# The end of the first graph attention in a two-layer graph transformer: bias on node rows, aggregation by tile, queries scaled on ScalarE, residual on transposed rows

### What is the reference?

```python
# graph part: two graph attentions (GAT), the first with 8 heads of 64
x_new = gat(x, W1, a_src1, a_dst1) + b1        # softmax over incoming edges, weighted sum of h = x @ W1
x_new = elu(layer_norm(x_new) * g1 + beta1)
x = x + x_new                                  # the second graph attention reads this
x_new = gat(x, W2, a_src2, a_dst2) + b2
out_graph = x + elu(layer_norm(x_new) * g2 + beta2)
# attention part, from the same rows
q, k, v = split(x_in @ W_qkv)
q = softmax(q, axis=-1)                        # over the 64 features of each head
k = softmax(k, axis=2)                         # over the nodes
out_attn = ((q @ (k.T @ v)) @ W_out) + b_out
```

### Which lines change?

- `b1` is added to the node rows `hx` (DVE, out of PSUM, 128x512 for each tile) instead of to the divided sums (four 128x256 additions). ACT no longer copies `hx`. Two of the four DVE passes that split `v1` move behind the split of the maxima.
- DVE takes the second tile's query maximum and does both query shifts behind the last two edge-weight groups instead of ahead of them.
- PE aggregates tile 0 with all heads, then tile 1.
- The queries are scaled on ACT: 16 operations of 128x64, each with its own scale column, instead of two DVE passes over 128x512.
- ACT once adds 1 to `beta1` early in the kernel, so rows carry y + 1; the exponential takes a bias of -1. ELU(y) + 1 is then one pass, `max(min(exp(y), 1), y + 1)`, called `grown`. PE transposes `grown`, and the residual is added while the transposed rows are taken out of PSUM, both tiles on DVE (before: one on ACT, one on DVE).
- The order on PE behind the key transposes is new, and the context product is cut in two halves around the node terms.
- The row-wise residual needs one more DVE pass over 128x1024 later (`mixed + xn`).

```diff
 # ScalarE
+            nc.scalar.activation(row["beta1"], row["beta1"], ACT.Identity, bias=ones[:, 0:1]).then_inc(beta_ready, 1)
...
-            hx_part(0)
...
-            hx_part(1)
+            act.wait_ge(hx_full, 2)
...
             mix_q(1)
             mix_v(1, (5, 4), (0,))
+            def scaled_q(t):
+                act.wait_ge(q_inverse, 1)
+                for h in range(H):
+                    part = q[:, t, h * HD:(h + 1) * HD]
+                    ins = nc.scalar.activation(part, part, ACT.Copy, scale=qsum[:, t, h:h + 1])
+                ins.then_inc(q_ready, 1)
+            scaled_q(0)
+            scaled_q(1)
             elu(0, (0,))
             mix_v(1, (5, 4), (1,))
-            for t in range(T):
-                act.wait_ge(ek_full, 2 + t + 1)
-                copy(ek[:, t, :], bank[2 + t][:, :]).then_inc(ek_ready, 1)
+            ek_part(0)
             elu(0, (1,))
+            ek_part(1)
...
-            xT_part(3, 0)
...
+            alT_part(1, 7)
             act.wait_ge(ctx_full, 2)
...
-            alT_part(1, 7)
 # VectorE
-            for c in range(C):
+            for t in range(T):
+                dve.wait_ge(hx_full, t + 1)
+                V.tensor_tensor(hx[:, t, :, 0:HD], bank[2 + t][:, :].rearrange("p (h n) -> p h n", h=H),
+                                row["b1"].rearrange("p (h n) -> p h n", h=H), ALU.add).then_inc(hx_ready, 1)
+            for c in (0, 1):
                 weight_low(Weight("v1"), c, c, 8 + c + 1)
...
+            for c in (2, 3):
+                weight_low(Weight("v1"), c, c, 8 + c + 1)
...
-            q_shift(1, (2, 3))
+            q_max(1, (2, 3), (0,))
             edge_weights(2)
             edge_weights(3)
+            q_max(1, (2, 3), (1,))
+            q_shift(1, (2, 3))
...
-                settle()
-                go(V.tensor_tensor(g_a[:, t, cols], g_a[:, t, cols], row["b1"][:, cols], ALU.add))
+            def growth(t):
+                dve.wait_ge(elu_exp, t + 1)
+                V.scalar_tensor_tensor(grown[:, t, :], g_b[:, t, :], 1.0, g_a[:, t, :], ALU.min, ALU.max)\
+                    .then_inc(xn_ready, 1)
+            def xT_grown(t, b):
+                cols = slice(t * P, (t + 1) * P)
+                dve.wait_ge(xT_full, T * 3 + t + 1)
+                dve.wait_ge(*xT_read[3])
+                V.scalar_tensor_tensor(xT[:, :, cols], bank[b][:, :].rearrange("p (c n) -> p c n", c=C), -1.0,
+                                       xT[:, :, cols], ALU.add, ALU.add).then_inc(xT_ready[t], 1)
-            q_norm(1)
+            q_sum(1, 0)
             divided(0, 0)
+            q_sum(1, 1)
+            settle()
+            V.reciprocal(qsum[:, :, :], qsum[:, :, :]).then_inc(q_inverse, 1)
+            divided(1, 0)
+            settle()
+            variance(4, 0, g_a[:, 0, :])
             divided(0, 1)
...
+            divided(1, 1)
+            settle()
             variance(4, 1, g_a[:, 1, :])
+            growth(0)
             centred(0, 1)
-            dve.wait_ge(xn_less_one, 1)
-            positive(0, x1g, 0)
             normal(0, 1)
-            negative(0, x1g, 0).then_inc(xn_ready, 1)
-            positive(0, x1g, 1)
-            negative(0, x1g, 1).then_inc(xn_ready, 1)
-            xT_part(3, 1)
+            xT_grown(0, 0)
+            growth(1)
+            xT_grown(1, 1)
             alT_part(1, 7)
...
-            go(V.scalar_tensor_tensor(mixed[:, :, :], x1g[:, :, :], -1.0, xa[:, :, :], ALU.add, ALU.add))
+            go(V.scalar_tensor_tensor(mixed[:, :, :], grown[:, :, :], -2.0, xa[:, :, :], ALU.add, ALU.add))
             rows_ready(1)
             settle()
+            go(V.tensor_tensor(mixed[:, :, :], mixed[:, :, :], xn[:, :, :], ALU.add))
 # TensorE
-            aggregate(0)
-            aggregate(1)
+            for t in range(T):
+                for u in range(2):
+                    aggregate(t, u)
             rows_split("v1", bank[4][:, :], 1).then_inc(v_full, 1)
             pe.wait_ge(q_shifted, 4)
             ek_made(1, (2, 3))
+            pe.wait_ge(y_ready, 2)
+            attention_weights(1, 7, 2).then_inc(wa_full, 1)
+            xT_made(3, grown, (0, 1), (0,))
             pe.wait_ge(q_ready, 4)
             pe.wait_ge(v_ready, 4)
             qT_made((4, 5))
+            xT_made(3, grown, (0, 1), (1,))
             pe.wait_ge(ek_ready, 4)
-            context(3)
-            pe.wait_ge(y_ready, 2)
-            attention_weights(1, 7, 2).then_inc(wa_full, 1)
-            xT_made(3, x1g, (0, 1))
+            context(3, (0, 1))
             pe.wait_ge(wa_ready, 3)
             node_rows(1, 7, 3)
+            context(3, (2, 3))
             gat2 = Weight("gat2")
             weights_in(gat2)
             pe.wait_ge(qT_ready, 2 + C)
             pe.wait_ge(ctx_ready, 4)
             mm(bank[5][:, :], xT_at(0, 0), gat2.at(0), start=True, stop=False)
```

More of the change, by code:

```diff
@@ L113, in gps_two_layers @@
         minus_half = sb("minus_half", [P, T])
+        minus_one = sb("minus_one", [P, 1])
         edges = sb("edges", [P, 2, ET])
@@ L155, in gps_two_layers @@
         g_b = diffused
-        x1g = xn
+        grown = g_b
         A2 = 2 * H + 2
@@ L233, in gps_two_layers @@
         kinv_ready, sign_loaded = sem("kinv_ready"), sem("sign_loaded")
-        xn_less_one, sum_full = sem("xn_less_one"), sem("sum_full")
+        beta_ready, q_inverse, sum_full = sem("beta_ready"), sem("q_inverse"), sem("sum_full")
         w_high, w_low = sem("w_high"), sem("w_low")
@@ L308, in _ @@
             then(nc.gpsimd.memset(minus_half[:, :], -0.5))
+            then(nc.gpsimd.memset(minus_one[:, :], -1.0))
             then(nc.gpsimd.memset(ident[:, :], 0.0))
@@ L338, in _ @@
             roots(3)
-            pool.wait_ge(xT_full, 6)
-            nc.gpsimd.tensor_scalar(xn[:, :, :], xn[:, :, :], -1.0, None, ALU.add).then_inc(xn_less_one, 1)
             roots(4)
@@ L393, in elu @@
                     act.wait_ge(y_ready, T * g + t + 1)
-                    nc.scalar.activation(g_b[:, t, :], g_a[:, t, :], ACT.Exp).then_inc(elu_exp, 1)
+                    if g:
+                        nc.scalar.activation(g_b[:, t, :], g_a[:, t, :], ACT.Exp).then_inc(elu_exp, 1)
+                    else:
+                        nc.scalar.activation(g_b[:, t, :], g_a[:, t, :], ACT.Exp, bias=minus_one[:, 0:1])\
+                            .then_inc(elu_exp, 1)
             def diffuse(i, banks):
@@ L457, in _ @@
                 nc.scalar.activation(hid[:, m, :], half(m // 2, m % 2), ACT.Relu).then_inc(up_ready, 1)
-            def hx_part(t):
-                act.wait_ge(hx_full, t + 1)
-                copy(hx[:, t, :, 0:HD], bank[2 + t][:, :].rearrange("p (h n) -> p h n", h=H)).then_inc(hx_ready, 1)
             def alT_part(g, b):
@@ L490, in _ @@
                 weight_high(Weight("q1"), c, 4 + c)
+            act.wait_ge(small_in, SMALLS)
+            act.wait_ge(consts, 2)
+            nc.scalar.activation(row["beta1"], row["beta1"], ACT.Identity, bias=ones[:, 0:1]).then_inc(beta_ready, 1)
             act.wait_ge(wa_full, 2)
@@ L518, in _, with ek_part @@
             mix_v(1, (5, 4), (0,))
+            def scaled_q(t):
[4 more added lines that the diff above has]
+                ins.then_inc(q_ready, 1)
+            def ek_part(t):
+                act.wait_ge(ek_full, 2 + t + 1)
+                copy(ek[:, t, :], bank[2 + t][:, :]).then_inc(ek_ready, 1)
+            scaled_q(0)
+            scaled_q(1)
             elu(0, (0,))
             mix_v(1, (5, 4), (1,))
-            for t in range(T):
-                act.wait_ge(ek_full, 2 + t + 1)
-                copy(ek[:, t, :], bank[2 + t][:, :]).then_inc(ek_ready, 1)
+            ek_part(0)
             elu(0, (1,))
+            ek_part(1)
             act.wait_ge(wa_full, 3)
             copy(wa[:, 2, 2 * H:A2], bank[7][:, 2 * A2 + 2 * H:3 * A2]).then_inc(wa_ready, 1)
-            xT_part(3, 0)
             act.wait_ge(kinv_ready, 1)
@@ L628, in bc, with q_max, q_sum, q_norm @@
                 return a.unsqueeze(len(a.shape)).broadcast_to(shape)
-            def q_shift(L, banks):
[L631 to L636, removed]
+            def q_max(L, banks, tiles=range(T)):
+                for t in tiles:
+                    dve.wait_ge(q_full, 2 * L + t + 1)
+                    go(V.tensor_reduce(qmax[:, t, :], bank[banks[t]][:, :].rearrange("p (h n) -> p h n", h=H),
+                                       AX.X, ALU.max))
+            def q_shift(L, banks):
                 for t in range(T):
                     settle(T - 1 - t)
-                    V.tensor_tensor(q[:, t, :].rearrange("p (h n) -> p h n", h=H), src(t),
+                    V.tensor_tensor(q[:, t, :].rearrange("p (h n) -> p h n", h=H),
+                                    bank[banks[t]][:, :].rearrange("p (h n) -> p h n", h=H),
                                     bc(qmax[:, t, :], [P, H, HD]), ALU.subtract).then_inc(q_shifted, 1)
-            def q_norm(L):
```

(62 more changed lines are left out.)

### What does the profiler show before the change?

One profiled execution on the slowest core, in us unless ns is written; L12 is line 12 of the kernel. 1 busy time (PEld: TensorE's weight loads), 2 busy tenths in 40 slices (PEclk: granted clock), 3 DMA queues, 4 the chain that ended last, 5 costly groups with the idle time before them and its releaser, 6 DMA issues.

```text
span 212.9 us, 2978 instructions
## 1 busy us (share of the span) xinstructions
PE 204.5 (96%) x1034; PEld 145.0 (68%) x1034; DVE 151.2 (71%) x433; ACT 70.0 (33%) x162; POOL 21.1 (10%) x36
## 2 busy tenths in 40 slices
PE   6999999999999999999999999999888999999994
PEld 4786465577577999874476888789684464588741
DVE  3799999978899662169365967989973688946302
ACT  2712866234220102145021158970155302104200
POOL 3860010000111100000024000000110002110000
PEclk9999999999999999999999999999999999999999
DMA  5999799945032230019000000000009200000002
GB/s 164 336 388 390 231 419 414 407 193 190 8 108 93 61 136 0 3 53 323 18 0 3 2 0 0 3 0 0 0 5 291 101 0 0 2 3 0 0 0 99
DMA packets 8957, 23.65 MB, mean 111 GB/s; under 512 B 2408, under 2 KB 2408, under 8 KB 8944
## 3 DMA queue, kind: packets, MB, share of 16 engines
q1 hardware_dynamic: 8656, 23.42, 30.5%
q10 hardware_dynamic: 288, 0.07, 0.1%
HBM read 22.95 MB, written 0.52 MB: 110 GB/s over the span
## 4 chain that ended last, share of the span: by engine, by line
PE 81%; DVE 15%; issue 2%; POOL 0%; ACT 0%; POOLq 0%; DVEq 0%
PE bank L1224 11%; PE bank L1316 10%; PE bank L1328 10%; PE bank L1198 9%; PE bank L1273 7%; PE bank L1372 6%; PE bank L1235 3%; PE bank L1279 3%; DVE ring L817 3%; PE bank L1386 3%; PE bank L1280 2%; PE bank L1340 2%; PE bank L1212 2%; DVE ring L820 2%; PE bank L1342 2%; PE bank L1341 2%
## 5 line engine op out<-in xcount | busy, mean ns | idle before, releaser
L1224 PE MATMUL bank<-raw,xT 128*128 128x512 f32 x56 | 25.0, 595 | 0.0
L316 POOL TENSOR_TENSOR rstd<-veps,minus_half 128x1 f32<-128x1 f32 x14 | 8.5, 609 | 151.3 <-DVE veps L590 128.5
L1316 PE MATMUL bank<-xT,raw 128*128 128x256 f32 x96 | 22.6, 385 | 0.0
L1372 PE MATMUL bank<-iota_bf 128*128 128x256 bf16 x134 | 20.1, 302 | 1.7 <-DVE iota_bf L793 1.7
L1328 PE MATMUL bank<-raw,ring 128*128 128x512 f32 x48 | 21.2, 594 | 0.0
L817 DVE TENSOR_SCALAR ring<-iota_bf,edges,radix 128x128 bf16<-128x128 bf16 x64 | 19.5, 340 | 0.0
L1316 PEld LDWEIGHTS bank<-xT,raw 128*128 128x128 f32 x96 | 17.6, 190 | 2.4
L1372 PEld LDWEIGHTS bank<-iota_bf 128*128 128x128 bf16 x134 | 14.6, 113 | 5.6 <-DVE iota_bf L793 1.7
L1224 PEld LDWEIGHTS bank<-raw,xT 128*128 128x128 f32 x56 | 10.2, 190 | 11.1 <-issue 11.0
L1328 PEld LDWEIGHTS bank<-raw,ring 128*128 128x128 f32 x48 | 9.0, 190 | 10.5 <-issue 10.4
L411 ACT ACTIVATE ring<-iota_bf,turn 128x256 bf16<-128x256 bf16 x32 | 13.3, 498 | 5.0 <-DVE turn L802 3.1
(11 more groups left out here) (267 smaller groups left out, 382.8 us busy)
## 6 DMA issues: line engine op xcount, KB each, us to landing
raw<-in_up SPq DMA_DIRECT2D x6, 512.0 KB, 9.3
raw<-in_down SPq DMA_DIRECT2D x6, 512.0 KB, 13.9
raw<-in_k SPq DMA_DIRECT2D x4, 512.0 KB, 5.8
raw<-in_q SPq DMA_DIRECT2D x4, 512.0 KB, 6.5
raw<-in_v SPq DMA_DIRECT2D x4, 512.0 KB, 7.5
raw<-in_out SPq DMA_DIRECT2D x4, 512.0 KB, 6.4
raw<-in_gat SPq DMA_DIRECT2D x4, 512.0 KB, 8.9
raw<-in_gnn SPq DMA_DIRECT2D x2, 512.0 KB, 11.1
```

The costliest lines, as they stand in the source:

```text
L1224: ins = mm(bank[banks[t]][:, :], xT_at(c, t), w.at(c), start=c == 0, stop=c == C - 1)
L1316: ins = mm(half(m // 2, m % 2), w.at(c, m * P, (m + 1) * P), xT_at(c), start=c == 0, stop=c == C - 1)
L1372: mm(half(b, 0), iota_bf[:, 0:P], iota_bf[:, :], start=True, stop=True)
```

### How long did it take before?

| | before |
|---|---|
| device time, median of 3 runs (lowest to highest) | 214.72 us (214.42 to 215.92) |
| span of the profiled execution | 212.9 us |
| PE busy | 204.5 us (96%) |
| DVE busy | 151.2 us (71%) |
| ACT busy | 70.0 us (33%) |
| PE busy from 149 to 154 us | 4.50 of 5.00 us |
| PE busy from 154 to 158 us | 3.03 of 4.00 us |
| PE busy from 158 to 163 us | 4.13 of 5.00 us |
| PE busy from 163 to 185 us | 22.00 of 22.00 us |

### What was predicted before the run?

PE was taken as the bound, with 2.33 us of idle time limiting the gain. Idle time of 2.1 us gains 0.2 us, the added DVE pass is absorbed to within 0.1 us: 214.5 us, range 213.3 to 215.7 us.

### Did it help?

The edit cost 0.59% of the run time.

The changed kernel took 216.13 us (median of 11 executions, 214.31 to 217.55) against 214.72 us of the kernel before (214.2 to 215.94, 11 executions): a ratio of 1.0059, with a 95% interval of 1.0032 to 1.0086. The median lies above the predicted range of 213.3 to 215.7 us. The ratios in this document leave out the executions that count as slow, over some 1.5% above the fastest of their kernel (one of the changed kernel's here, three in the third experiment), while the medians and counts hold all. A ratio is also not simply the quotient of the two medians.

A forecast was written before the change was run, and what follows sets the result against it.

The forecast's parts named there:

- PE is the limit and its idle time bounds the gain: From 143 us to the second attention's start PE idles only 2.33 us, 1.1% of the time, which bounds the gain.
- The three new waits of PE: Ahead of weight product, second tile's transposes and second attention's first product: about 0.65, 0.55 and 0.9 us idle.
- the old 2.33: PE's idle time before the change, 143 us to second attention: 1.46 us for v, 0.87 us for transposed rows.
- The sum is 2.1 us of idle time instead of 2.33 us, so 0.2 us gained.: PE up to the second attention: three waits total 2.1 us against two totalling 2.33 us, gaining 0.2 us.
- The bias additions on the node rows: On DVE, in a stretch where PE is always busy; claimed to cost nothing.
- The extra DVE pass over 128x1024: Costs 1.22 us, absorbed to within 0.1 us by 1.3 us of DVE idle in two later waits for PE.
- The way to slower that was named: Sixteen small ACT operations delay exponential, copies and query transposes, third wait stays: 217.0 us; slower by over 1%, chance 0.07.

The follow-up runs named there:

- the third experiment: The changed kernel with the context product whole again ahead of the node terms on PE, ACT's order left as changed; 215.97 us against 214.78 us, ratio 1.002.

### Why was the prediction wrong?

The main cause of the outcome: the change makes a third wait of PE, 0.96 us for the block-diagonal copy of the context product on ACT, and behind it the chip grants TensorE's clock at half for a stretch that costs 1.55 us, in many executions. Executions in which the clock stayed up (undisturbed ones, below) took 214.3 to 214.7 us, no more than before (214.1 to 215.2 us). With eight throwaway products in that wait, the path unchanged, the kernel took 214.77 us against 214.78 us before and none of ten executions had two stretches, against seven of 21 of the changed kernel. With the wait removed, by the old order of the context product on PE and of its copies on ACT, it took 214.04 us against 215.72 us of the kernel before beside it, ratio 0.994 (0.9906 to 0.9975), and again no execution had two stretches.

- **That PE is the limit and its idle time bounds the gain, as its work stays the same.** Right in the main: the undisturbed executions moved by no more than tenths, and when the wait was removed they gained 1.1 us. But PE's work did not quite stay the same, as the next point shows.
- **The three new waits of PE: for the normalised rows, for the second tile's grown rows, for the block-diagonal copy.** Forecast about 0.65, 0.55 and 0.9 us, measured 0.41, 0.51 and 0.96 us, so 1.88 us of idle time instead of the old 2.33. The 0.45 us between them did not reach the end: the stage, from the first product behind the aggregation to the second attention's first product, took 12.7 us before and after. Much of it went into the cuts themselves: the context product in two pieces of 1.06 and 1.16 us was one of 2.03 us before, the transposes of 0.63 and 0.66 us one of 1.07 us, together 0.41 us more.
- **"The sum is 2.1 us of idle time instead of 2.33 us, so 0.2 us gained."** This is the step that failed. It priced an idle microsecond of PE at one microsecond, whichever place it stands in, and took the granted clock of the one profile before, 1.00 everywhere, as given. In the changed kernel the clock fell some 2.6 us after the new wait of 0.96 us had ended, behind a stretch in which PE was busy for 4.04 of 5.00 us (160 to 165 us; before 4.50 of 5.00 us). The runs put 0.74 more stretches of 1.5 us on an execution, 1.1 us, in place of the 0.2 us gained. Why this wait brings a stretch, and the old ones of 1.46 and 0.87 us never a second one in 55 executions, is not shown: the old 0.87 us stood ahead of the same products with two-column and two-row operands.
- **The bias additions on the node rows fall where PE is always busy, and cost nothing.** Right: PE was busy for 10.00 of 10.00 us from 120 to 130 and from 130 to 140 us, before and after.
- **The extra DVE pass over 128x1024, 1.22 us, is absorbed in DVE's waits for PE.** Right, 5.46 us against 5.47 us from the weighted sum's start to the second statistics.
- **The way to slower that was named: the sixteen small ACT operations hold back the exponential.** It did not come. They took 3.93 us and ended 0.21 us before the exponential could start. Times of 217.3 to 217.6 us do occur, but by two stretches at half clock; that they lie near the 217.0 us named is luck.
- **The range.** Its upper end was 215.7 us. The three times of before held one of 215.92 us beside 214.42 and 214.72 us. By its time that was an execution with one stretch at half clock, as 22 of 55 were; read as such it would have said that this kernel's clock does not always stay up. The forecast gave such stretches no term, in the sum or in the range.

The Trainium skill's page "TensorE: Matmul & The Clock Gate", section "What's actually happening", says that the array's clock has two states, 1.2 and 2.4 GHz, set by how busy PE has been lately, and that the observation runs freely, not reset at a kernel's start. By that rule one and the same list of products may or may not meet the fall. The traces agree as far as they reach: granted clocks are 0.50 or 1.00 with mixtures only in slices that hold the change, and the same kernel ran with none, one and two stretches. But busy time as the profile counts it does not tell when the clock falls: it also fell behind 5.00 of 5.00 us of busy time, as the last section shows.

What stays open: when such a wait brings the fall and when not. In the kernel before with the context product cut in halves and its copies moved back on ACT, and nothing else of the change, the same wait of 0.96 us brought no second stretch in four executions. And throwaway products fill the idle time and give PE work at once, so it is shown that the wait without work brings the stretch, not what about it does.

### What carries over to other kernels?

A wait of TensorE can have a second price beside its length, half clock some microseconds later: look at the granted clock of every execution, not of the one profiled, and count stretches at half clock before comparing medians. When an order is changed on one engine, change the order of the engine that serves it too; here, with the context product whole again on PE, the whole gain of 1.1 us hung on one small ACT operation that stood ahead of two copies on which PE waited. Throwaway products in an unavoidable wait kept the path as it was and took the additional stretch away, 214.77 instead of about 216 us.

### What did the runs show of the hardware?

The kernel before also meets the half clock, in 22 of 55 executions. None of these was profiled. But four profiled executions of the other kernels have a stretch between 117 and 123 us, where the change does nothing, one of them the kernel before with only the context product cut in halves. The following is from another of the four, the changed kernel with the context product whole again on PE but ACT's order left as changed: us, busy, clock and the rest as above.

```profile
core 0: us, PE busy (x), PEclk, DMA share, GB/s
...
160.00:165.00 5.00, 3.78 (x18) 1.00 0.77 270
165.00:170.00 5.00, 5.00 (x20) 1.00 0.00 0
```

```profile
113.00:118.00 5.00, 5.00 (x31) 1.00 0.01 3
118.00:119.00 1.00, 1.00 (x6) 0.87 0.00 0
119.00:122.00 3.00, 3.00 (x9) 0.50 0.01 3
122.00:123.00 1.00, 1.00 (x6) 0.92 0.00 0
```

```profile
PEclk9999999999999999999999699999999999999999
```

In this execution PE was busy for only 3.78 of 5.00 us from 160 to 165 us, and the clock stayed at 1.00; it fell in another place, from about 118.7 to 122.2 us (slice 23 of 40). There PE had no idle time at all in the 5 us before: it ran, among others, sixteen products with operands of 16 rows, twelve of 16x256, mostly 0.28 us each, and four of 16x16, up to 0.25 us each. Its products of 128x512 were spaced at 0.43 us there instead of 0.23 us. So a PE that the profile calls fully busy can lose its clock too, and a gap of idle time alone does not foretell a fall. The kernel before runs the same products there, in its profiled execution at a granted clock of 1.00.
